# One written-out order of all stages across tiles, with separate moments for each norm

### What does this kernel compute?

```python
tn = (t - mean(t)) * rsqrt(var(t) + 1e-5) * ln_gamma + ln_beta
h  = concat([cls_tok, einsum('bnp,pd->bnd', tn, W) + b])
# attention, one head of width 192, on layernorm(h)
q, k, v = split(layernorm(h) @ W_attn)
h  = h + softmax(q @ k.T / sqrt(192), axis=-2) @ v
# ffn stage, on hidden = layernorm(h); its result is added to h
normed = ln(hidden, g1, b1)
scores = sigmoid(normed @ Wr + br)
idx    = the 6 of 37 tokens with the lowest scores
attn_out = 12-head attention(normed) @ Wo + bo        # used for idx only
pooled = sum(scores * normed) / (sum(scores) + 1e-6)
mix    = (normed + scores * pooled) @ Wm + bm
hh     = hidden + where(idx, attn_out, mix)
out    = h + hh + gelu(ln(hh, g2, b2) @ W1 + bf1) @ W2 + bf2
```

### What does the change do?

The turns are written out anew, and `prev_`, `old_`, `next_` and `after_` name a stage of another tile: one, two before, one or two after. The last part of a tile (`flip3`, `context`, `out`, `scatter`, `norm3`, `flip4`) moves into the next tile's turn, among that tile's `sums`, `token` and `norm1`; its `up` and `down` follow, some `down` two turns later. The last `patch` and `squares` of a tile move from the turn before into its own. Unit 1 falls further behind unit 0. In the first turn `norm1.0`, `flip1.0`, `uv.0` and `score.0` come ahead of `rows.0`. The buffers `bn` and `mv` get one slot for each of the three norms, and `qk` and `rows` use the two spare banks instead of banks of the units. The arithmetic and the number of matmuls stay as they are. In the diff, the rest of the last orders, and the places where `stats` and `normalise` get the new index, are cut.

```diff
--- before.py
+++ after.py
@@ -69,38 +69,50 @@
 NGB = 2 * CH * SH + CH + 1
 
 
-PROLOGUE = "attn.0 start.0 squares.0 squares.1 patch.0 patch.1 bias.0"
-
-FIRST_TURN = """
-    sums.0 patch.2 token.0 squares.2 patch.3 squares.3 qk.0 rows.0 norm1.0 sums.1 rows.1 flip1.0 token.1 rows.2
-    uv.0 score.0 norm1.1 rows.3 weigh.0 flip1.1 attend.0 uv.1 score.1 next_squares.0 next_patch.0 norm2.0 weigh.1 flip2.0
-    attend.1 project.0 norm2.1 router.0 rank.0 flip2.1 next_squares.1 next_patch.1 pool.0 project.1 pick.0 router.1 rank.1
-    query.0 next_squares.2 next_patch.2 pool.1 pick.1 logits.0 query.1 logits.1 shares.0 next_squares.3 next_patch.3
-    shares.1 flip3.0 next_patch.4 flip3.1 context.0 next_squares.4 context.1 out.0 scatter.0 next_patch.5 out.1 norm3.0
-    scatter.1 next_squares.5 flip4.0 norm3.1 flip4.1
+PROLOGUE = """
+    start.0 bias.0 squares.0 squares.1 patch.0 patch.1 patch.2 attn.0 squares.2
 """
 
-TURN = """
-    sums.0 up.0 token.0 up.1 up.2 norm1.0 sums.1 up.3 flip1.0 up.4 token.1 up.5 uv.0 norm1.1 up.6 flip1.1 score.0 up.7 uv.1
-    weigh.0 score.1 up.8 attend.0 next_squares.0 up.9 next_squares.1 up.10 norm2.0 up.11 weigh.1 flip2.0 next_patch.0 attend.1
-    next_squares.2 project.0 router.0 norm2.1 rank.0 flip2.1 next_patch.1 next_squares.3 pool.0 pick.0 project.1
-    router.1 rank.1 query.0 next_patch.2 pool.1 pick.1 down.0 query.1 logits.0 logits.1 shares.0 down.1 down.2 shares.1
-    flip3.0 down.3 flip3.1 context.0 context.1 down.4 next_squares.4 out.0 down.5 scatter.0 out.1 next_patch.3 norm3.0 scatter.1
-    next_patch.4 next_squares.5 next_patch.5 flip4.0 norm3.1 flip4.1
+TURN_0 = """
+    sums.0 patch.3 squares.3 token.0 norm1.0 qk.0 flip1.0 sums.1 uv.0 token.1 score.0 rows.0 norm1.1 weigh.0 rows.1 rows.2
+    flip1.1 attend.0 rows.3 norm2.0 uv.1 score.1 flip2.0 weigh.1 next_patch.0 attend.1 project.0 norm2.1 flip2.1
+    next_squares.0 next_patch.1 router.0 rank.0 project.1 router.1 rank.1 pick.0 pool.0 query.0 pool.1 next_squares.1
+    pick.1 logits.0 query.1 next_squares.2 shares.0 next_patch.2 logits.1 flip3.0 shares.1 next_patch.3 context.0
+    next_squares.3 next_patch.4 out.0
 """
 
-LAST_TURN = """
-    sums.0 up.0 token.0 up.1 up.2 norm1.0 sums.1 up.3 flip1.0 up.4 token.1 up.5 uv.0 norm1.1 up.6 flip1.1 score.0 up.7 uv.1
...
-    norm3.0 down.4 down.5 flip4.0 scatter.1 last_up.0 last_up.1 last_up.2 norm3.1 last_up.3 flip4.1
-    last_up.4 last_up.5 last_up.6 last_up.7 last_up.8 last_up.9 last_up.10 last_up.11 last_down.0
-    last_down.1 last_down.2 last_down.3 last_down.4 last_down.5
+TURN_1 = """
+    sums.0 prev_flip3.1 prev_scatter.0 squares.4 squares.5 prev_context.1 patch.5 prev_norm3.0 prev_flip4.0 token.0
+    prev_out.1 prev_up.0 prev_up.1 prev_scatter.1 norm1.0 sums.1 prev_up.2 prev_up.3 prev_up.4 prev_up.5 flip1.0
+    next_squares.0 next_squares.1 prev_norm3.1 token.1 prev_down.0 prev_flip4.1 uv.0 norm1.1 prev_up.6 flip1.1 score.0
+    uv.1 weigh.0 score.1 attend.0 weigh.1 next_patch.0 norm2.0 prev_up.7 attend.1 prev_up.8 flip2.0 norm2.1 prev_up.9
+    prev_up.10 project.0 router.0 flip2.1 rank.0 prev_up.11 pool.0 project.1 router.1 next_squares.2 pick.0 rank.1
+    next_patch.1 next_squares.3 query.0 pool.1 pick.1 logits.0 query.1 next_patch.2 shares.0 logits.1 prev_down.1
 """
 
-ORDERS = [FIRST_TURN, TURN, TURN, LAST_TURN]
+TURN_2 = """
+    sums.0 prev_flip3.0 prev_shares.1 patch.3 prev_context.0 squares.4 prev_flip3.1 old_down.2 prev_out.0 prev_context.1
+    prev_scatter.0 old_down.3 prev_out.1 squares.5 patch.4 prev_norm3.0 prev_flip4.0 patch.5 prev_up.0 token.0
...
+    next_patch.2
+"""
+
+TURN_3 = """
+    sums.0 prev_flip3.0 old_down.3 prev_flip3.1 prev_context.0 prev_context.1 patch.3 prev_out.0 token.0 squares.5
+    prev_out.1 prev_scatter.0 prev_norm3.0 patch.4 prev_scatter.1 old_down.4 prev_flip4.0 patch.5 prev_up.0 norm1.0
...
+    context.0 prev_down.3 out.0 flip3.1 scatter.0 context.1 norm3.0 prev_down.4 prev_down.5 out.1 flip4.0 scatter.1 up.0
+    up.1 up.2 up.3 up.4 norm3.1 flip4.1 up.5 up.6 up.7 up.8 up.9 up.10 up.11 down.0 down.1 down.2 down.3 down.4 down.5
+"""
+
+ORDERS = [PROLOGUE, TURN_0, TURN_1, TURN_2, TURN_3]
 
 
 def items(order):
@@ -161,8 +173,8 @@
         x_row = [x[0:GT] for x in x_rows]
         mom = per_unit("mom", [GT, 7, GROUPS])
         sq = per_unit("sq", [GT, GROUPS, len(CLASSES)])
-        bn = per_unit("bn", [GT, GROUPS, 6])
-        mv = per_unit("mv", [GT, GROUPS, 2])
+        bn = per_unit("bn", [GT, 3, GROUPS, 6])
+        mv = per_unit("mv", [GT, 3, GROUPS, 2])
         sc = per_unit("sc", [GT, 16, GROUPS])
         h = per_unit("h", [GT, GROUPS, D])
         e = per_unit("e", [GT, GROUPS, D])
@@ -233,24 +245,16 @@
 
         def turns(eng, do):
 
-            def run(i, order):
-                for name, k in order:
-                    tile = i
-                    if name in ("up", "down"):
-                        tile = i - 1
-                    elif name.startswith("last_"):
-                        name = name[5:]
-                    elif name.startswith("next_"):
-                        name, tile = name[5:], i + 1
+            steps = {"old": -2, "prev": -1, "next": 1, "after": 2}
+            for n, order in enumerate(ORDERS):
+                for name, k in items(order):
+                    tile = max(0, n - 1)
+                    when, _, rest = name.partition("_")
+                    if when in steps:
+                        name, tile = rest, tile + steps[when]
                     t = Tile(eng, tile)
-                    if name in ("patch", "squares", "down") and k >= len(t.groups):
-                        continue
                     if name in do:
                         do[name](t, k)
-
-            run(0, items(PROLOGUE))
-            for i in range(NT):
-                run(i, items(ORDERS[i]))
 
         def bank(u, k):
             return ps[:, 3 * u + k, :]
@@ -569,13 +573,13 @@
 
             def qk(t, _):
                 dve.wait_ge(s["qk_mm"], 1)
-                v.tensor_copy(w_qk[:], bank(0, 2)[0:DH2, 0:2 * D].rearrange("p (c n) -> p c n", c=2)).then_inc(s["qk_ev"], 1)
+                v.tensor_copy(w_qk[:], spare(0)[0:DH2, 0:2 * D].rearrange("p (c n) -> p c n", c=2)).then_inc(s["qk_ev"], 1)
 
             def rows(t, n):
 
                 dve.wait_ge(s["rows_mm"], n + 1)
                 dst, _, lo, hi = ROW_PARTS[n]
-                at_ = bank(1, 1 + n % 2)[DH2:DH2 + 1, 0:hi - lo]
+                at_ = spare(n)[DH2:DH2 + 1, 0:hi - lo]
                 v.tensor_tensor(dst[DH2:, 0, lo:hi], at_, dst[DH2:, 0, lo:hi], ALU.add).then_inc(s["rows_ev"], 1)
                 if n % 2 == 1:
                     k = ROW_PARTS[n][1] - 1
@@ -598,21 +602,22 @@
                 t.unit("m_var", u)
                 v.tensor_scalar(m[:, 3, 0:n], m[:, 2, 0:n], 0.0, EPS, ALU.max, ALU.add).then_inc(s["m_veps"], US)
 
-            def stats(t, u, src, written, name, agg, outs):
+            def stats(t, u, no, src, written, name, agg, outs):
+
                 n = t.n(u)
                 for g in range(n):
                     t.group(written, u, g)
-                    v.bn_stats(bn[u][:, g, :], src[u][:, g, :]).then_inc(s[name], t.gs(u, g))
+                    v.bn_stats(bn[u][:, no, g, :], src[u][:, g, :]).then_inc(s[name], t.gs(u, g))
                 for g in range(n):
                     t.group(name, u, g)
-                    v.bn_aggr(mv[u][:, g, :], bn[u][:, g, :]).then_inc(s[agg], t.gs(u, g))
+                    v.bn_aggr(mv[u][:, no, g, :], bn[u][:, no, g, :]).then_inc(s[agg], t.gs(u, g))
                 for ready, dst, fac, add in outs:
                     t.unit(agg, u)
-                    v.tensor_scalar(sc[u][:, dst, 0:n], mv[u][:, 0:n, 1], fac, add, ALU.mult, ALU.add).then_inc(s[ready], US)
-
-            def normalise(t, u, src, r, name):
+                    v.tensor_scalar(sc[u][:, dst, 0:n], mv[u][:, no, 0:n, 1], fac, add, ALU.mult, ALU.add).then_inc(s[ready], US)
+
+            def normalise(t, u, no, src, r, name):
                 for g in range(t.n(u)):
-                    v.tensor_scalar(e[u][:, g, :], src[u][:, g, :], mv[u][:, g, 0:1], sc[u][:, r, g:g + 1],
+                    v.tensor_scalar(e[u][:, g, :], src[u][:, g, :], mv[u][:, no, g, 0:1], sc[u][:, r, g:g + 1],
                                     ALU.subtract, ALU.mult).then_inc(s[name], t.gs(u, g))
 
             def token(t, u):
...
             def flip2(t, u):
                 t.unit("zT_mm", u)
                 v.tensor_copy(eT[u][0:DH2, 1, 0:t.tok(u)], bank(u, 1)[0:DH2, 0:t.tok(u)]).then_inc(s["zT_d"], US)
                 t.before("base2", u)
                 for g in range(t.n(u)):
-                    v.tensor_scalar(hid[u][:, g, :], h[u][:, g, :], mv[u][:, g, 0:1], sc[u][:, 4, g:g + 1],
+                    v.tensor_scalar(hid[u][:, g, :], h[u][:, g, :], mv[u][:, 1, g, 0:1], sc[u][:, 4, g:g + 1],
                                     ALU.subtract, ALU.mult).then_inc(s["hid_done"], t.gs(u, g))
 
```

(46 more changed lines are left out.)

### Where does the old version spend its time?

One profiled execution on the slowest core, in us unless ns is written; L12 is line 12 of the kernel. 1 busy time (PEld: TensorE's weight loads), 2 busy tenths in 40 slices (PEclk: granted clock), 3 DMA queues, 4 the chain that ended last, 5 costly groups with the idle time before them and its releaser, 6 DMA issues.

```text
span 419.0 us, 6557 instructions
## 1 busy us (share of the span) xinstructions
PE 367.8 (88%) x2024; PEld 302.6 (72%) x2024; DVE 214.8 (51%) x779; ACT 174.4 (42%) x570; POOL 71.9 (17%) x81
## 2 busy tenths in 40 slices
PE   3997989997689899998969899999969879989996
PEld 2996667786567667897747577899837646878686
DVE  3524755465661436487473346467566255767301
ACT  2143126453326845342324866342333835550420
POOL 3001100130320112130320110140221020421200
PEclk9899889999659799999989999999999989999999
DMA  8999993082900000008660000001000000000001
GB/s 185 241 245 227 225 223 100 2 195 78 219 1 2 0 2 2 0 19 187 156 160 3 0 0 2 0 11 33 10 0 2 0 1 1 2 25 10 18 8 41
DMA packets 9852, 27.61 MB, mean 66 GB/s; under 512 B 681, under 2 KB 5201, under 8 KB 9099
## 3 DMA queue, kind: packets, MB, share of 16 engines
q1 hardware_dynamic: 9819, 27.21, 27.7%
HBM read 25.38 MB, written 1.82 MB: 65 GB/s over the span
## 4 chain that ended last, share of the span: by engine, by line
PE 66%; issue 7%; DVE 7%; ACT 6%; SPq 5%; DMA 4%; POOL 3%; DVEq 0%; ACTq 0%; POOLq 0%
PE ps L886 11%; PE ps L1054 9%; PE ps L1042 5%; DMA wz<-in_wz_dram 4%; PE ps L875 4%; PE ps L1043 4%; PE ps L900 4%; SPq L302 3%; PE ps L942 3%; PE ps L941 3%; PE ps L908 2%; PE ps L921 2%; PE ps L963 2%; PE ps L1029 2%; PE ps L1014 2%
## 5 line engine op out<-in xcount | busy, mean ns | idle before, releaser
L886 PE MATMUL ps<-w_eff,x_col 120*111 120x193 f32 x320 | 56.7, 331 | 1.3 <-DMA x_col<-in_x_col_dram 1.3
L886 PEld LDWEIGHTS ps<-w_eff,x_col 120*111 120x111 f32 x320 | 53.0, 178 | 1.9 <-DMA x_col<-in_x_col_dram 1.6
L1054 PE MATMUL ps<-w,late 128*111 128x192 f32 x264 | 45.2, 327 | 0.1
L1042 PE MATMUL ps<-z2T,w 97*128 97x333 f32 (+1 forms) x96 | 38.7, 489 | 6.3 <-ACT late L533 6.3
L1054 PEld LDWEIGHTS ps<-w,late 128*111 128x111 f32 x264 | 42.4, 176 | 0.6 <-issue 0.2
L1043 PE MATMUL ps<-z2T,w 96*128 96x333 f32 (+1 forms) x96 | 36.9, 469 | 0.0
L875 PE MATMUL ps<-cst,e 111*96 111x111 f32 x132 | 22.0, 282 | 15.5 <-DVE e L615 14.8
L448 ACT ACTIVATE x_row<-x_row 111x588 f32<-111x588 f32 (+1 forms) x88 | 34.0, 392 | 2.5 <-DMA x_row<-in_x_row_dram 2.5
L875 PEld LDWEIGHTS ps<-cst,e 111*96 111x96 f32 x132 | 15.0, 135 | 24.4 <-DVE e L615 20.0
L533 ACT ACTIVATE late<-ps 128x333 f32<-128x333 f32 (+1 forms) x48 | 19.7, 424 | 31.1 <-PE ps L1043 30.9
L1042 PEld LDWEIGHTS ps<-z2T,w 97*128 97x128 f32 x96 | 19.2, 219 | 13.6 <-ACT late L533 10.4
(11 more groups left out here) (137 smaller groups left out, 717.8 us busy)
## 6 DMA issues: line engine op xcount, KB each, us to landing
x_row<-in_x_row_dram SPq DMA_DIRECT2D x6, 1260.0 KB, 13.2
x_col<-in_x_col_dram SPq DMA_DIRECT2D x6, 1248.8 KB, 9.1
late<-in_w_tok_dram SPq DMA_DIRECT2D x7, 450.0 KB, 11.7
out_dram<-base SPq DMA_DIRECT2D x21, 83.2 KB
x_row<-in_x_row_dram SPq DMA_DIRECT2D x2, 840.0 KB, 22.8
x_col<-in_x_col_dram SPq DMA_DIRECT2D x2, 832.5 KB, 17.1
wz<-in_wz_dram SPq DMA_DIRECT2D x1, 673.8 KB, 18.6
w<-in_w_dram SPq DMA_DIRECT2D x1, 672.0 KB, 19.3
```

The source lines that it names most:

```text
L886: last = t.matmul(spare(k)[0:GT, 0:WCOL], x_col[u][:, j, g * GT:(g + 1) * GT], w_eff[:, j, :], start=(j == 0), stop=(j == CH - 1))
L1042: t.matmul(o, w1[:, 0, m * 128:(m + 1) * 128], z2T[u][:, 0, 0:tile.tok(u)], start=True, stop=False)
L1054: last = t.matmul(spare(k)[0:GT, 0:D], gelu_t[u][:, m, g * GT:(g + 1) * GT], w2[:, m, :], start=(m == 0), stop=(m == FC - 1))
```

### How fast was the old version?

| | us |
|---|---|
| median of 3 runs (422.48 to 424.69) | 423.47 |
| the profiled execution's own time | 420.79 |
| its span in the trace | 419.0 |
| TensorE busy with matmuls | 367.8 (88% of the span) |
| TensorE weight loads (overlap the matmuls) | 302.6 |
| VectorE / ScalarE / GpSimd busy | 214.8 / 174.4 / 71.9 |
| mean granted clock of TensorE | 0.95 |

### What did the forecast say?

TensorE was taken to set the time, busy 367.8 of 419.0 us. Gains of 9 (hand-overs), 4 (clock), 3 (start) and 3 (short stalls) less 2 (coupling) make 17 us, so 423.5 becomes about 406.5, range 397 to 416.

### Did it help?

The edit saved 12.6% of the run time.

The changed kernel takes 369.69 us (median of 4 runs, 368.74 to 370.20), the kernel before 422.98 us beside it (421.86 to 424.69): ratio 0.8735, 95% interval 0.8698 to 0.8771, or 53.3 us less. The profiled execution took 369.9 us, span 368.1. Executions of a kernel that took over 1.5% longer than its fastest one, one of them 736.34 us, are left out of all medians and ratios.

The account below looks back on a forecast made before the run.

Parts of the forecast that it names:

- Only idle time and clock can move: On TensorE, busy 367.8 of 419.0 us and idle 51.2: the change leaves its matmuls alone.
- The three hand-overs between tiles: Where one tile hands over to the next: 14.0 us of TensorE idle time, two thirds expected back, 9 us.
- The clock gives 4 us: After the first hand-over, 29 us at clock 0.79: filled, it may keep its clock, worth 5.5 us, counted as 4.
- The start gives 3 us: At the start, uv.0 and score.0 ahead of rows.0 use the wait for wz until 41.1, some 3 us.
- The turns' own short waits: Within the turns, the wider distance between the units closes some of the short stalls, 3 us.
- The coupling of two tiles: Engines' programs coupled across two tiles: VectorE and ScalarE can be held by one tile's stage, costing 2 us.
- What the prediction feared: At three turns, a wrong place makes TensorE wait on the other tile: 6 us each, 425 or above; slower, chance 0.05.
- The separate moments cost nothing: The separate moments of the norms cost nothing and only free VectorE's order.

### Why was the prediction right in its direction and far off in its size?

It forecast 406.5 us (397 to 416) and the kernel takes 369.69. The whole gain is the order of the stages: with all stages in their old order and the rest of the change kept, the kernel takes 423.7 us, 1.0007 of the kernel before. The main cause within the order is where the filler stages (`up`, `down`, `patch`, `squares`) stand in the one list that all engines follow. With every other stage in its new place and these four kinds put back behind their old neighbours in the three later turns, the kernel takes 417.9 us: 48.2 of the 53.3 us are gone. With `up` and `down` alone put back it takes 429.5 us, with `patch` and `squares` alone 400.4 us. These losses overlap with those of the other parts and can't be summed with them, and they are measured in the new order of the other stages: they show that this order needs its filler places, not that the places would give as much in the old one.

- **Only idle time and clock can move.** Right. The same 2024 matmul instructions took 347.7 instead of 367.8 us, and TensorE's idle time fell from 51.2 to 20.4 us.
- **The three hand-overs between tiles have 14.0 us of idle time, of which 9 come back.** The mechanism was right and the term too small. From the last stages of one tile to `uv.0` of the next, 1.1 us of idle time are left, so 13 came back. (The prediction also said that only the chain of `flip4`, `sums`, `token` and `norm1` stood there; the old list has `up.0` to `up.4` among it too.) With the new order kept but the old tile's last stages fenced off from the new tile's first ones, the kernel takes 391.7 us, 22.0 more. About half of that, 11.0 us, is idle time, and 10.3 us are longer matmuls at a mean clock of 0.969 instead of 0.989, which a count of idle time alone doesn't hold.
- **The clock gives 4 us.** Mis-sized. It was counted for one stretch of 29 us behind the first hand-over. The mean clock rose from 0.95 to 0.99 over the whole run, and the matmuls became 20.1 us shorter. Seventeen executions of the kernel before spread from 418.70 us at 0.962 to 427.08 us at 0.939, by 3.0 to 3.6 us for each 0.01 of mean clock; carried on to 0.99 that is an estimate of 12 to 14 us of the kernel's time. In the kernel with `up` and `down` put back, a wait of 3.8 us ahead of `attend` is followed by 13.3 us at a granted clock of 0.50, the lower level, 1.2 GHz. The Trainium skill, "TensorE: Matmul & The Clock Gate", section "Loop structure matters more than you think", says that whether matmuls stay at full clock is determined by the loop nest around them. The traces agree for a written-out order, as order alone moved the mean from 0.95 to 0.99.
- **The start gives 3 us.** Mis-sized. With the prologue and the first turn in the old order the kernel takes 380.3 us, 10.6 more. Taking `uv.0` ahead of the wait for the weights `wz` was seen; that the rest of the first turn would run closer too was not, and the lead is kept to the end.
- **The turns' own short waits give 3 us, through the wider distance between the units.** This is the step that failed, in its size and its mechanism. The turns from `uv` to `scatter` had 21.3 us of idle time (the sum of window less TensorE busy over the four tiles) and have 5.9 after: 15.4 us came back. It isn't the distance: with the units as far apart as in the changed kernel and only the filler put back, TensorE is idle for 24.8 us in the three later turns, against 15.3 in the kernel before and 4.6 in the changed one. The prediction used the filler only at the hand-overs. The filler does two things in the turns. On TensorE it covers the wait of a stage for VectorE, ScalarE or GpSimd, if it stands just ahead of that stage. On ScalarE its own part, a Gelu or four squares, stands in the same strict order, and if it comes between a unit's exp and the copies that `attend` reads, it delays them: 3.23 us of wait ahead of `attend` with two `squares` there (four activations each), 3.80 us with two Gelu and two table loads there. The new order keeps `up` out from between `score.0` and `score.1`, and so ScalarE changes its table 18 times instead of 22, at 1.28 us each. The Trainium skill, "ScalarE: Activation LUTs", section "Table sets: the hidden batching unit", advises to batch activations by table set. The trace shows the fewer loads, 5.1 us less of ScalarE, and no run here shows what they are worth by themselves. They aren't the whole: with only `patch` and `squares` put back there are 18 loads too, and 30.7 us are lost.
- **TensorE doesn't step past a waiting stage.** In the kernel with the fenced hand-overs, `flip1.0` of the last tile waits 5.72 us for VectorE, and an `up` whose data and bank had been ready for 4.7 us of it is run only behind `flip1.0`, 6.1 us after it could. The Trainium skill, "PSUM — Partial Sum Buffer", section "Engine vs sequencer instructions", says that matmuls start and complete in program order; this trace agrees. This is why a ready matmul helps only in the right place.
- **The coupling of two tiles costs 2 us.** Not seen in the changed kernel, where TensorE's longest wait in the three later turns is 1.46 us. What the prediction feared, a stage in a wrong place that makes the kernel slower than before, is real in another order: with `up` and `down` alone put back it takes 429.5 us, 1.0227 (1.0089 to 1.0366) of the kernel before.
- **The separate moments cost nothing.** Right within the interval: with them, and the old order, the ratio is 1.0007 (0.9947 to 1.0068).

What stays open: how the gain splits between `up` and `down`, and whether the new filler places would help as much around the old chain of stages. Setting only the last stages of a tile (`norm3`, `flip4`, `scatter.1`) among the next tile's first ones, in the otherwise old order, gave about 13 us (409.4), and that kernel has a new wait of 5.46 us of its own. Taking the shared hand-overs out of the new order cost 22. So the parts depend on one another.

### What carries over to other kernels?

Where all engines follow one written order, a filler has a place on each engine: put it just ahead of the stage that will wait on TensorE, and off ScalarE's path between an exp and the copies behind it. Sum the idle time of the whole run, the dense part too, before calling an order full: here 21 us of 51 lay within the turns, and 15 of them came back. Add to an idle gap the low-clock stretch that the trace shows behind it; with the hand-overs fenced off again, 11.0 us of idle time came with 10.3 us of longer matmuls.

### What did the runs show of the hardware that was not expected?

- A wait that is short in itself was followed by half clock. In the changed kernel the only low stretch between start and end comes at a wait of 1.46 us: the window from 189.3 to 193.1 has a clock of 0.55, the one from 187.0 to 189.3 has 1.00, with TensorE busy 0.84 of its 2.3 us.
- The kernel before spread by 8.4 us (418.70 to 427.08) over seventeen executions, in step with the mean granted clock (0.962 to 0.939). Four executions of the changed kernel, at 0.989 to 0.999, spread by 1.5 us, the four of the kernel before beside them by 2.8. The order with fewer waits was also the steadier one here, as far as four executions tell.
- Work added in order to keep TensorE busy was not free even where the trace showed waits: 67 extra matmuls put in front of ten waits added 9.3 us of busy time, took away 4.7 us of idle time, and won nothing.
